# A fixed order of their own for the last seven slots of a two-layer graph network kernel

### What is the reference?

```python
h = maximum(layernorm(x), 0)                      # layer 0
m = h @ map_w.T + map_b
n = m_heads / norm(m_heads)
cos_adj = (n @ n.T * ~adj) > 0.1
p = softmax(where(adj, NEG, (m@q_w.T + q_b) @ (m@k_w.T + k_b).T / 8)) * keep
a = cos_adj * p
v = h @ gcn_map_w.T + gcn_map_b
x1 = x + relu((a @ v @ gcn_W.T) / (a.sum(-1) + 1))
h1 = maximum(layernorm(x1), 0)                    # layer 1
p1 = softmax(where(adj, h1@Wq @ (h1@Wk).T / 8, -max))
out = x1 + (p1 @ (h1@Wv)) @ Wo + bo
```

### What was edited?

The slots up to 125 keep their order. For the last seven, named a to g (n = 126 to 132), each engine gets a list of its own, and the banks an order of their own (`LATE_UNITS`). The scores of graph 127 go to `m_sb` and `sq_t`, which the features no longer use there. In slots a and b the lower part of e is subtracted by DVE and not by GpSimd. The stores of the output count on two semaphores instead of one. A wait that `output` had moves into `start_unit`.

```diff
--- before.py
+++ after.py
@@ -66,21 +66,45 @@
      ("lk", -3)),
 )
 BANKS = 4
+LATE = 2
+LATE_UNITS = (
+    (-2, "s1a"), (-2, "s1b"), (-2, "wo"), (-2, "lv"), (-1, "lq"), (-1, "lk"), (0, "s1a"), (0, "s1b"), (-1, "o1e"), (-1, "o1o"),
+    (0, "lv"), (-1, "wo"), (1, "lq"), (1, "o1e"), (1, "lk"), (1, "o1o"), (0, "wo"), None, (2, "s1a"), (2, "s1b"), (2, "lv"),
+    (1, "wo"), (2, "wo"), (3, "o1e"), (3, "o1o"), (3, "wo"), (4, "wo"),
+)
 
 
 class Unit:
 
 
 
-    def __init__(self, bank, before, full):
-        self.bank, self.before, self.full = bank, before, full
+    def __init__(self, bank, before, full, last):
+        self.bank, self.before, self.full, self.last = bank, before, full, last
+
+
+def place_units(graphs):
+
+    order = [(u, what, 0 <= u + ahead < graphs) for u in range(FIRST_SLOT, graphs - LATE) for what, ahead in UNITS[u % 2]]
+    order += [(graphs + u[0], u[1], True) if u else (None, None, False) for u in LATE_UNITS]
+    units, used, last, full = {}, [0] * BANKS, [None] * BANKS, 0
+    for place, (u, what, there) in enumerate(order):
+        bank = place % BANKS
+        units[u, what] = Unit(bank, used[bank], full + 1, last[bank])
+        if there:
+            used[bank] += 1
+            full += 1
+            last[bank] = (u, what)
+    return units
 
 
 class Slot:
 
+
+    units = {}
 
     def __init__(self, n, i, graphs):
         self.n, self.i, self.graphs = n, i, graphs
+        self.late = n >= graphs - LATE
         self.odd = n % 2
 
     def at(self, f):
@@ -99,17 +123,7 @@
 
     def unit(self, name, back=0):
 
-        t = self.n - back
-        place, used, full = 0, [0] * BANKS, 0
-        for u in range(FIRST_SLOT, t + 1):
-            for what, ahead in UNITS[u % 2]:
-                if u == t and what == name:
-                    return Unit(place % BANKS, used[place % BANKS], full + 1)
-                if 0 <= u + ahead < self.graphs:
-                    used[place % BANKS] += 1
-                    full += 1
-                place += 1
-        raise KeyError(name)
+        return self.units[self.n - back, name]
 
 
 FIRST_SLOT = -6
@@ -140,8 +154,13 @@
 
 def over_slots(engine, graphs, body):
 
-    for n in range(FIRST_MIXED, graphs + 5):
+    for n in range(FIRST_MIXED, graphs - LATE):
         body(Slot(n, None, graphs))
+
+
+def late_slots(graphs):
+
+    return [Slot(n, None, graphs) for n in range(graphs - LATE, graphs + 5)]
 
 
 def build(nc, x, adj, map_w, map_b, q_w, q_b, k_w, k_b, gcn_map_w, gcn_map_b, gcn_W, Wq, Wk, Wv, Wo, bo, out):
@@ -157,6 +176,8 @@
     SCALE = float(DK) ** -0.5
     LOG_EXP_SCALE = math.log(EXP_SCALE)
     assert DK == 64 and DH == 64 and H == 8 and H1 == 4
+
+    Slot.units = place_units(B)
 
     with ExitStack() as ctx:
         def sb(name, shape, dt=F32):
@@ -230,6 +251,15 @@
         e_ec = sb("e_ec", [P, 2, H, P])
         e_sb = e_ec[:, 0]
         e_hl = e_ec[:, 1].rearrange("p h n -> p (h n)").bitcast(F16).rearrange("p (s h n) -> p s h n", s=2, h=H)
+        e_last = m_sb[:, :, :].rearrange("p c n -> p (c n)").rearrange("p (h n) -> p h n", h=H)
+        e_last_hl = sq_t[:, :, :].rearrange("p c n -> p (c n)").bitcast(F16).rearrange("p (s h n) -> p s h n", s=2, h=H)
+
+        def e_of(s):
+            return e_last if s.n == B - 1 else e_sb
+
+        def e_hl_of(s):
+            return e_last_hl if s.n == B - 1 else e_hl
+
         ec_t = sb("ec_t", [P, 2, H, P], F16)
 
 
@@ -306,7 +336,7 @@
         et_in = sem("et_in")
         p1_in = [sem(f"p1_in{i}") for i in range(2)]
         o1_in = sem("o1_in")
-        y_out = sem("y_out")
+        y_out = [sem(f"y_out{i}") for i in range(2)]
         unit_full = sem("unit_full")
         unit_out = [sem(f"unit_out{i}") for i in range(BANKS)]
         s_full = sem("s_full")
@@ -455,7 +485,7 @@
                     settle(sp, settled_sp, s.i)
                     wait(sp, av_full, s.at(lambda t: t))
                     settle(sp, settled_sp, s.i)
-                    sp.dma_start_transpose(ec_t[:, part], e_hl[:, part].rearrange("p h n -> p (h n)")).then_inc(et_in, 16)
+                    sp.dma_start_transpose(ec_t[:, part], e_hl_of(s)[:, part].rearrange("p h n -> p (h n)")).then_inc(et_in, 16)
 
             def load_adj(s):
                 if s.has(3):
@@ -476,7 +506,7 @@
                     u = s.unit("wo")
                     sp.wait_ge(unit_out[u.bank], u.before + 1)
                     settle(sp, settled_sp, s.i)
-                    sp.dma_start(out[s.graph(-5)], ybuf[:, s.n % 2, :]).then_inc(y_out, 16)
+                    sp.dma_start(out[s.graph(-5)], ybuf[:, s.n % 2, :]).then_inc(y_out[s.n % 2], 16)
 
             def turn_x(s):
                 for a in range(2):
@@ -522,7 +552,39 @@
             sp.wait_ge(lw_done, 3)
             early_slots(B, slot)
             over_slots(sp, B, slot)
-            sp.wait_ge(y_out, 16 * B)
+            a, b, c, d, e, f, g = late_slots(B)
+            turn_o1(a)
+            turn_h1(a)
+            load_residual(a)
+            turn_e(a, 0, e_hi)
+            turn_h1(b)
+            turn_e(a, 1, e_lo)
+            store(a)
+            load_residual(b)
+            turn_e(b, 0, e_hi)
+            turn_e(b, 1, e_lo)
+            turn_p1(a, 4)
+            turn_p1(a, 3)
+            turn_h1(c)
+            turn_o1(b)
+            turn_h1(d)
+            turn_p1(c, 4)
+            turn_o1(c)
+            store(b)
+            turn_p1(c, 3)
+            turn_o1(d)
+            store(c)
+            turn_p1(e, 4)
+            turn_o1(e)
+            turn_p1(e, 3)
+            store(d)
+            turn_o1(f)
+            store(e)
+            turn_o1(g)
+            store(f)
+            store(g)
+            for i in range(2):
+                sp.wait_ge(y_out[i], 16 * (B // 2))
 
         @block.gpsimd
         def _(pool):
@@ -709,6 +771,29 @@
             nc.gpsimd.memset(v_sb[:, 0, :, :, DK:DK + 1], 1.0).then_inc(ones_in, 1)
             nc.gpsimd.memset(v_sb[:, 1, :, :, DK:DK + 1], 0.0).then_inc(ones_in, 1)
             over_slots(pool, B, slot)
+            a, b, c, d, e, f, g = late_slots(B)
+            h1_lower(a)
+            v_lower(a)
+            norm_l1(a)
+            h1_lower(b)
+            keep_and_block(a)
+            p1_lower(a, 4)
+            keep_and_block(b)
+            p1_lower(a, 3)
+            norm_l1(b)
+            h1_lower(c)
+            norm_l1(c)
+            o1_lower(b, 5)
+            h1_lower(d)
+            p1_lower(c, 4)
+            o1_lower(b, 4)
+            p1_lower(c, 3)
+            o1_lower(d, 5)
+            o1_lower(d, 4)
+            p1_lower(e, 4)
+            p1_lower(e, 3)
+            o1_lower(f, 5)
+            o1_lower(f, 4)
 
         @block.scalar
         def _(act):
@@ -728,7 +813,7 @@
                     act.wait_ge(mx_done, s.at(lambda t: t + 1))
                     nc.scalar.activation(neg_mx[:, :], mx[:, :], ACT.Copy, bias=LOG_EXP_SCALE, scale=-SCALE).then_inc(neg_mx_done, 1)
                     act.wait_ge(neg_mx_done, s.at(lambda t: t + 1))
-                    exp_rows(e_sb[:, :, :], neg_mx[:, :], H, e_done, row_sum[:, s.n % 2, :])
+                    exp_rows(e_of(s), neg_mx[:, :], H, e_done, row_sum[:, s.n % 2, :])
 
             def l1_exp(s, behind):
                 if s.has(-behind):
@@ -744,8 +829,9 @@
             def e_upper(s):
                 if s.has(0):
                     act.wait_ge(ec_done, s.at(lambda t: t + 1))
-                    wait(act, et_in, s.at(lambda t: 32 * t))
-                    nc.scalar.activation(e_hl[:, 0], e_sb[:, :, :], ACT.Copy).then_inc(e_hi, 1)
+                    if not s.late or s.n == B - 2:
+                        wait(act, et_in, s.at(lambda t: 32 * t))
+                    nc.scalar.activation(e_hl_of(s)[:, 0], e_of(s)[:, :, :], ACT.Copy).then_inc(e_hi, 1)
 
             def v_upper(s, name, ahead):
                 if s.has(ahead):
@@ -880,6 +966,36 @@
             act.wait_ge(prep_copied, len(PREP))
             act.wait_ge(ones_in, ONES)
             over_slots(act, B, slot)
+            a, b, c, d, e, f, g = late_slots(B)
+            scores_exp(a)
+            h1_rows(a)
+            h1_upper(a)
+            e_upper(a)
+            lv_upper(a)
+            scores_exp(b)
+            l1_exp(a, 4)
+            e_upper(b)
+            l1_exp(a, 3)
+            lqk_upper(b, "lq", lq_hl, LQ)
+            lqk_upper(b, "lk", lk_hl, LK)
+            h1_rows(b)
+            h1_upper(b)
+            o1_upper(b, 5)
+            h1_rows(c)
+            h1_upper(c)
+            l1_exp(c, 4)
+            o1_upper(b, 4)
+            l1_exp(c, 3)
+            lv_upper(c)
+            lqk_upper(d, "lq", lq_hl, LQ)
+            o1_upper(d, 5)
+            lqk_upper(d, "lk", lk_hl, LK)
+            o1_upper(d, 4)
+            l1_exp(e, 4)
+            l1_exp(e, 3)
+            lv_upper(e)
+            o1_upper(f, 5)
+            o1_upper(f, 4)
 
         @block.vector
         def _(dve):
@@ -887,22 +1003,29 @@
```

(103 more changed lines are left out.)

### Where does the old version spend its time?

How to read it: one execution, slowest core, us unless ns; L and a number is a source line. 1 busy time by engine, 2 the same in 40 slices (tenths; PEclk the granted TensorE clock), 3 DMA queues, 4 the chain that set the end, 5 groups by cost and what they waited for, 6 DMA issues and landing times.

```text
span 2714.2 us, 78928 instructions
## 1 busy us (share of the span) xinstructions
PE 2603.4 (96%) x30809; PEld 2075.9 (76%) x30809; DVE 2066.0 (76%) x3457; ACT 1699.2 (63%) x4501; POOL 2013.7 (74%) x2332
## 2 busy tenths in 40 slices
PE   5789999999999999999999999999999999999985
PEld 3577788787788778778887877787787788778763
DVE  4368877877887887888788787878777777887772
ACT  1257666666766666666676666666666666666662
POOL 0477787777778777877877787787778778778861
PEclk7899999999999999999999999999999999999997
DMA  3146566566556655655665666566555655656652
GB/s 106 36 83 117 98 119 123 105 115 119 113 110 120 124 107 115 117 117 111 119 124 106 115 117 115 108 121 123 109 112 120 115 111 120 120 110 115 110 99 64
DMA packets 829123, 299.08 MB, mean 110 GB/s; under 512 B 772560, under 2 KB 778192, under 8 KB 828752
## 3 DMA queue, kind: packets, MB, share of 16 engines
q1 hardware_dynamic: 828752, 294.04, 56.0%
HBM read 75.80 MB, written 33.55 MB: 40 GB/s over the span
## 4 chain that ended last, share of the span: by engine, by line
PE 82%; DVE 5%; ACT 3%; POOL 3%; DMA 3%; issue 2%; SPq 1%; ACTq 0%; DVEq 0%; POOLq 0%
PE unit_ps L1280 45%; PE unit_ps L1288 22%; PE s_ps L1338 3%; PE unit_ps L1298 2%; PE unit_ps L1357 2%; DVE lk_hl L981 2%; DMA o_t<-o_hl 2%; PE s_ps L1298 2%; ACT lk_hl L835 2%; PE unit_ps L1372 1%; PE c_ps L1298 1%; PE unit_ps L1348 1%; PE unit_ps L1383 1%; DVE qk_hl L956 1%; POOL h_hl L591 1%
## 5 line engine op out<-in xcount | busy, mean ns | idle before, releaser
L721 ACT ACTIVATE e_ec<-e_ec,neg_mx 128x128 f32<-128x128 f32 x1024 | 396.0, 388 | 4.2
L1280 PE MATMUL unit_ps<-h_t,w_m_hi 128*128 128x256 f16 x2048 | 343.0, 275 | 9.4 <-DMA h_t<-h_hl 9.4
L1280 PE MATMUL unit_ps<-h_t,w_k_hi 128*128 128x256 f16 x2048 | 344.7, 274 | 0.0
L1280 PE MATMUL unit_ps<-h_t,w_q_hi 128*128 128x256 f16 x2048 | 342.8, 273 | 0.0
L1288 PE MATMUL unit_ps<-w_v_hi,h_t 128*128 128x512 f16 x1024 | 325.0, 379 | 0.0
L572 POOL TENSOR_TENSOR p_hl<-p_sb,p_hl 128x512 f16<-128x512 f32 x128 | 148.4, 1159 | 224.5 <-ACT p_hl L742 224.5
L577 POOL TENSOR_TENSOR e_ec<-e_ec 128x1024 f16<-128x1024 f32 x128 | 291.6, 2278 | 15.3 <-ACT e_ec L748 15.3
L1280 PE MATMUL unit_ps<-h_t,w_m_lo 128*128 128x256 f16 x1024 | 280.7, 274 | 0.0
L1280 PE MATMUL unit_ps<-h_t,w_k_lo 128*128 128x256 f16 x1024 | 280.2, 274 | 0.0
L1280 PE MATMUL unit_ps<-h_t,w_q_lo 128*128 128x256 f16 x1024 | 279.1, 273 | 0.0
L956 DVE TENSOR_TENSOR qk_hl<-qk_sb,qk_hl 128x512 f16<-128x512 f32 x128 | 176.0, 1375 | 130.2 <-ACT qk_hl L810 130.2
(11 more groups left out here) (186 smaller groups left out, 7748.6 us busy)
## 6 DMA issues: line engine op xcount, KB each, us to landing
xa<-in_x_dram SPq DMA_DIRECT2D x128, 256.0 KB, 3.6
xres<-in_x_dram SPq DMA_DIRECT2D x128, 256.0 KB, 2.8
out_dram<-ybuf SPq DMA_DIRECT2D x128, 256.0 KB, 2.5
h_t<-h_hl SPq DMA_TRANSPOSE x256, 3.2
ec_t<-e_ec SPq DMA_TRANSPOSE x256, 3.2
adj_in<-in_adj_dram SPq DMA_DIRECT2D x128, 16.0 KB, 2.1
p_t<-p_hl SPq DMA_TRANSPOSE x128, 3.3
o_t<-o_hl SPq DMA_TRANSPOSE x128, 3.4
```

Of the source, the lines that this page charges most:

```text
L721: ins = nc.scalar.activation(e[:, h, :], e[:, h, :], ACT.Exp, bias=neg[:, h:h + 1], scale=SCALE, accum_out=sums[:, h:h + 1])
L1280: ins = nc.tensor.matmul(out, w[a][:, i, c * P:(c + 1) * P], h[:, :, b, i, :], start=n == 0, stop=n == len(passes) - 1)
```

### What were the times without the change?

| | |
|---|---|
| time, median of 3 runs | 2714.92 us (2714.8 to 2715.74) |
| the profiled execution: its own time, its span | 2716.03 us, 2714.2 us |
| TensorE matmul busy, of the span | 2603.4 us, 96% |
| VectorE (DVE), GpSimd, ScalarE busy | 76%, 74%, 63% |
| mean granted TensorE clock, of full speed | 0.983 |
| DMA transposes h_t, ec_t, p_t, o_t: issue to landing, median | 3.2, 3.2, 3.3, 3.4 us |

### What was predicted before the run?

TensorE bounds the unchanged steady slots, a chain of latencies the drain's end. From 2714.9 us, 12.3 off for the earlier transpose, 1.1 off for the store, 2 added for outputs: 2703.5 us, range 2697.5 to 2709.5.

### Faster or slower?

Run time stayed within half a per cent, down by 0.47%.

| | before | after |
|---|---|---|
| median | 2715.43 us (6 runs, 2714.8 to 2716.55) | 2703.62 us (6 runs, 2699.72 to 2707.85) |
| ratio to before | | 0.9953, 95% interval 0.9943 to 0.9964 |
| profiled execution: time, span | 2716.03, 2714.2 us | 2705.11, 2703.3 us |

What follows compares the result with a forecast made beforehand.

Steps and rivals of the forecast that it cites:

- hinge: In the drain, the transpose of the last graph's normalised rows, issued at 2669.29 us before, leaves 12 us earlier.
- The steady slots stay as they are: Slots before the last seven: TensorE is the limit and banks and waits come out the same.
- The last transpose of normalised rows leaves at about 2657 us: In the drain, the transpose of the last graph's normalised rows leaves 12 us earlier than 2669.29 us.
- The last graph's scores get a buffer of their own, mask at about 2630: Last graph's scores, masked at 2636.15 us before: own buffer and attended rows ahead of the gate give about 2630.
- Its gate some 3 us earlier, the subtraction about 1.2 us on DVE: Last graph's gate, at 2642.68 us before, comes some 3 us earlier; each DVE subtraction takes about 1.2 us, GpSimd's 2.1.
- Weighted sums at 2648 to 2649: Last graph's weighted sums, behind layer-1 scores at 2657.22 us before, now stand ahead, at about 2648 to 2649.
- From there little changes: From the last normalised rows' transpose to the end, lq, lk, scores, softmax, transposes and outputs change little.
- Two outputs ahead of the last sums cost some 2 us: Two outputs, seven 0.5 us matmuls each, behind the last layer-1 values may hold TensorE some 2 us too long.
- The o transpose ahead of a store, 1.1 us: At the end, one store no longer stands ahead of the last o transpose, worth about 1.1 us.
- The strongest way to a slower kernel: Drain: fixed orders on five in-order queues block one another, TensorE falls to its lower clock; 2717 us; slower: 0.02.

### Why the prediction came out, and where it did not

The prediction was 2703.5 us, and 2703.62 us was measured. Its hinge (the early transpose of the last graph's normalised rows) and its direction hold; one of the causes it named, a second buffer, hardly counts, one that it left out does, and several sizes were off in ways that cancelled. Below, the drain is what runs from slot 126's first mask to the end; e are the gated softmax weights of layer 0, lq and lk the queries and keys of layer 1, p its softmax weights, o its attended rows ahead of the output.

The main cause, as the runs show it: before, the layer norms of graphs 125 and 127 stood behind layer-1 work that nobody waited for as urgently, in the in-order queues of GpSimd and ScalarE (p subtractions, exponentials, the e subtraction). In the chain of the kernel before (`ve` is a norm's first instruction; the p subtraction ahead of the second norm ended at 2665.02):

```profile
2631.94 1.16 POOL p_hl L572
2633.10 1.83 POOL e_ec L577
...
2635.16 1.16 POOL p_hl L572
...
2636.40 0.19 POOL ve L648
...
2645.29 4.43 PE unit_ps L1280 x24
...
2665.10 0.19 POOL ve L648
...
2672.51 4.47 PE unit_ps L1280 x24
```

The changed order takes them ahead: graph 125's norm starts 5.4 us into the drain and not 12.6, graph 127's 28.0 and not 41.3. With only graph 127's norm and normalised rows put back behind that work, the drain went from 77.7 to 85.1 us and the kernel took 2711.2 us. With slot 126 alone in its old order the drain took 81.4 us and the kernel 2706.8; that graph 125's norm carries those 3.7 us is read from its chain, where lq waits for that norm's transpose, and was not tried alone. With slot 126's old order and graph 127's weighted sums and norm both put back, the drain took 88.6 us against 90.4 in the kernel before: 10.9 of the 12.7 us gained were gone. By the times, 0.14% of the 0.47% remained then, with an interval of 0.03 to 0.25%.

- "The steady slots stay as they are": yes, though not to the letter, as their wait for the stores counts on two semaphores too. From the first graph's reciprocal on DVE to slot 126 it took 2468.0 us before and 2467.1 after. The profiled execution of the changed kernel reaches slot 126 1.8 us later, but the offset is there (2.7 us) at the first graph already, and the eight profiled executions wander over 9 us there.
- "The last transpose of normalised rows leaves at about 2657 us": it left at 2657.77, 11.5 us earlier in absolute times and 13.3 us earlier counted from slot 126.
- "The last graph's scores get a buffer of their own, mask at about 2630": measured 2631.0, but this is the step that failed as a cause. With one buffer again the mask came 5.3 us later, the weighted sums of graph 127 only 0.9, and the drain took 78.9 us, 1.2 more. That is no more than the clock alone moves: lq and lk took 5.88 to 7.34 us in four kernels with the same order up to there. What set the weighted sums of graph 127 in the changed kernel was graph 126's e and the matmuls of lq and lk in front of them; with the mask of graph 127 out of its way, graph 126's gate even came earlier.
- "Its gate some 3 us earlier, the subtraction about 1.2 us on DVE": 3.05 us by absolute times; DVE took 1.22 and 1.34 us where GpSimd took 2.13. The Trainium skill, GPSIMD Engine Reference, Key points, puts DVE at roughly twice GpSimd's speed in elementwise work; here it is 1.6 to 1.7 times.
- "Weighted sums at 2648 to 2649": 2649.1. They are needed early but were not the point: with them early and only the norm late, 7.4 us of the gain were gone.
- Left out: the norm of graph 125. In the old order it sat behind three subtractions on GpSimd, and lq of slot 127 waited for its transpose; slot 126's order is worth 3.7 us, of which 2.5 are the later start of lq. Left out too: the output that stood between lq and lk of slot 127. With the old orders of slot 126 and of graph 127's sums and norm back, but no output between lq and lk, lk was done 27.3 us into the drain and not 31.9 as before; at the end 1.8 us were left, and no run shows how much of them is the output's.
- "From there little changes": three things changed, and together they gained 1.6 us more up to the last layer-1 scores (14.9 instead of 13.3). The last lq had to wait for layer-1 values and an output on TensorE, and started 5.8 us after its transpose was issued and not 3.2. For that it took 2.6 us at a granted clock of 1.00, where it had taken 4.5 us at 0.62 after 3.8 us of idling. And lk followed it after 0.4 us and not 3.3, as no output stands between them. (The scores came 0.6 us later behind lk.) Windows of 10 us (busy time and instructions of TensorE, weight loads, DVE, ScalarE, GpSimd, then granted clock, DMA share, GB/s), first before:

```profile
2670.00:2680.00 10.00, 5.83 (x31) 3.82 (x32) 1.35 (x3) 1.10 (x2) 0.67 (x1) 0.70 0.21 40
```

and after, both around the last lq; 0.5 would be the lower level, 1.2 GHz, throughout, and 1.00 the higher, 2.4 GHz:

```profile
2660.00:2670.00 10.00, 9.90 (x92) 7.75 (x92) 2.82 (x6) 3.40 (x6) 2.27 (x3) 0.92 0.55 98
```

- "Two outputs ahead of the last sums cost some 2 us": from the last layer-1 scores to the last sums it took 3.2 us more (14.8 against 11.6). But the larger part was elsewhere: ScalarE stood at the rounding of graph 125's o, which waited 4.1 us for a transpose to land, in front of the exponentials. With these two swapped the exponentials came 2.0 us earlier and the kernel took 2700.3 us, the lowest median of all, though its interval overlaps the changed kernel's. About 1.2 us are left for the output on TensorE: it ended at 2686.2, and the p transpose that the sums also need had landed at about 2684.8. The prediction's 2 us stood for the outputs alone.
- "The o transpose ahead of a store, 1.1 us": from the last sums to the end 17.1 us against 18.1, so 1.0. The transpose was issued 1.2 us after the end of the output in front of it, and is now issued 0.1 us after it.

The sum as it was meant, -12.3 - 1.1 + 2 = -11.4; as measured in the drain, -13.3 - 1.6 + 3.2 - 1.0 = -12.7, and 1.8 us of wander in front of it. The agreement of the end to 0.1 us is luck; that of the hinge is not.

The strongest way to a slower kernel, in-order queues that block one another while TensorE runs at its lower clock, did happen in one place (ScalarE at the rounding of o, 2.0 of those 3.2 us), and it was too small to matter; the mean granted clock of the drain was 0.79 before and 0.78 after. The Trainium skill, Perfetto Trace Analysis, Optimization Strategy, notes that a kernel can have several regimes in which the most contended engine changes. Here the drain is a regime of its own, but TensorE stays the busiest engine in it: 53.6 of the 92 us from 2622 us on before the change, DVE 37.5. No engine is full there, and the order in the queues decides.

### What carries over to other kernels?

In the drain of a software pipeline ask of each in-order queue which item the last result waits for, and what stands ahead of it only because the steady order had it so; most of the gain was in two short norms, 1.4 us of work each, and about 1 us in the large buffer (what the faster engine for one subtraction gave was not tried alone). Before crediting a second buffer, follow its consumer: here it made a mask 5 us earlier, and the weighted sums behind it 0.9 us. An instruction that waits for a transfer should not stand ahead of one whose inputs are there: one such swap made the exponentials 2.0 us earlier and the traced drain 2.9 us shorter.

### What did the runs show of the hardware?

- The same 48 matmuls in the same place (lq and lk of slot 127) took 5.88 to 8.21 us over the seven kernels that have them back to back: part of them ran at the lower clock after the idle time in front, and how long that part was differed from kernel to kernel. A difference of 1 to 2 us in a drain can be this alone.
- Runs of one kernel spread more than those before the change suggested: 2714.8 to 2716.6 us in the first six of the kernel before, 2711.4 to 2722.8 us in 14 and 2709.5 to 2719.1 us in 19 later ones.
